# A half's last scores one product sooner on TensorE, in a kernel of a state-space mixer and a feed-forward layer

**Trace summary.** One profiled execution on the slowest core, in us unless ns is written; L12 is line 12 of the kernel. 1 busy time (PEld: TensorE's weight loads), 2 busy tenths in 40 slices (PEclk: granted clock), 3 DMA queues, 4 the chain that ended last, 5 costly groups with the idle time before them and its releaser, 6 DMA issues.

```text
span 903.5 us, 37522 instructions
## 1 busy us (share of the span) xinstructions
PE 692.1 (77%) x16880; PEld 532.4 (59%) x16880; DVE 807.9 (89%) x1589; ACT 479.5 (53%) x717; POOL 440.5 (49%) x578
## 2 busy tenths in 40 slices
PE   2257967977788768787698769876988779866887
PEld 1245655666566656565566556655665556655776
DVE  5667988999999999989999999999998999999612
ACT  2165665636483647456473638464744757353343
POOL 3000043493466554574448446665457444945450
PEclk9687997998899998999899989999798989986689
DMA  6022301221031101310022103110130102100000
GB/s 211 0 73 70 129 4 38 70 73 31 3 101 53 50 8 50 103 47 11 27 78 76 31 3 101 53 50 8 50 103 27 30 27 72 31 9 2 15 15 26
DMA packets 19152, 44.22 MB, mean 49 GB/s; under 512 B 3136, under 2 KB 9424, under 8 KB 18864
## 3 DMA queue, kind: packets, MB, share of 16 engines
q1 hardware_dynamic: 18992, 41.82, 14.2%
HBM read 39.13 MB, written 2.49 MB: 46 GB/s over the span
## 4 chain that ended last, share of the span: by engine, by line
PE 50%; DVE 23%; issue 10%; ACT 6%; POOL 4%; DMA 0%; POOLq 0%; ACTq 0%; DVEq 0%
PE ps L469 19%; PE ps L566 8%; PE ps L485 6%; DVE ps L1367 5%; DVE AB L1367 3%; POOL C L1157 3%; PE ps L406 3%; DVE rec_t L1325 3%; DVE ZS L1329 3%; DVE raw L1367 2%; PE ps L665 2%; DVE E L1408 2%; PE ps L505 2%; PE ps L649 2%; DVE rt L1344 1%
## 5 line engine op out<-in xcount | busy, mean ns | idle before, releaser
L469 PE MATMUL ps<-V,w_ring 128*128 128x256 f32 x1024 | 262.6, 404 | 34.7 <-ACT raw L905 19.9
L469 PEld LDWEIGHTS ps<-V,w_ring 128*128 128x128 f32 x1024 | 194.8, 199 | 78.7 <-issue 28.8
L1329 DVE TENSOR_TENSOR ZS<-ZS,rec_t 128x128 f32<-128x128 f32 x512 | 151.8, 335 | 0.0
L1325 DVE TENSOR_TENSOR rec_t<-AB,ZS 128x128 f32<-128x128 f32 x512 | 150.3, 332 | 0.3
L566 PE MATMUL ps<-C,raw 32*32 32x32 f32 x8192 | 97.8, 203 | 54.9 <-issue 40.4
L566 PEld LDWEIGHTS ps<-C,raw 32*32 32x32 f32 x8192 | 87.8, 114 | 77.5 <-issue 77.1
L895 ACT ACTIVATE sq<-ps 128x512 f32<-128x512 f32 x128 | 76.6, 599 | 102.5 <-PE ps L469 101.9
L1157 POOL TENSOR_TENSOR C<-AB,raw 128x1024 f32<-128x1024 f32 x32 | 75.6, 2388 | 75.4 <-DVE AB L1367 75.4
L1146 POOL TENSOR_TENSOR raw<-AB,E 128x1024 f32<-128x1024 f32 x16 | 38.1, 2384 | 106.0 <-DVE AB L1367 106.0
L905 ACT ACTIVATE raw<-ps 128x512 f32<-128x512 f32 x128 | 75.3, 594 | 17.1 <-POOL C L1157 8.8
L1367 DVE TENSOR_TENSOR ps<-raw,ps 128x1024 f32<-128x1024 f32 x64 | 78.2, 1222 | 6.3 <-PE ps L505 5.3
(11 more groups left out here) (180 smaller groups left out, 1370.5 us busy)
## 6 DMA issues: line engine op xcount, KB each, us to landing
w_ring<-in_w_bc SPq DMA_DIRECT2D x64, 512.0 KB, 3.4
x_scratch<-raw SPq DMA_DIRECT2D x1, 1024.0 KB, 3.9
xt<-in_x SPq DMA_DIRECT2D x8, 128.0 KB, 2.2
out_y<-xn_pad SPq DMA_DIRECT2D x8, 128.0 KB, 2.2
x<-x_scratch SPq DMA_DIRECT2D x7, 128.0 KB, 3.5
coef<-in_sel SPq DMA_DIRECT2D x1, 512.0 KB, 5.5
w_conv<-in_conv_w SPq DMA_DIRECT2D x1, 512.0 KB, 4.7
w_ring<-in_w SPq DMA_DIRECT2D x2, 256.0 KB, 2.8
```

What stands on the lines that cost most here:

```text
L469: mm = pe.matmul(ps[:, 6 + u % 2, TB * i:TB * i + TB], weights[:, half, P * g4:P * g4 + P], V[:, half, :], start=(half == 0), stop=(half = ...
L1325: dve.tensor_tensor(rec_t[:, gh], m, two_ways(ZS, *src, r), ALU.mult).then_inc(rec_m, 1)
L1329: dve.tensor_tensor(two_ways(ZS, *new, r), two_ways(ZS, *old, r), rec_t[:, gh], op).then_inc(rec_a, 1)
```

**Starting point.**

- time, median of 3 runs: 906.12 us (905.3 to 910.44)
- the profiled execution: its time, its span: 905.3 us, 903.5 us
- TensorE busy (matmuls; weight loads): 692.1 us (77%); 532.4 us (59%)
- VectorE busy: 807.9 us (89%)
- ScalarE busy: 479.5 us (53%)
- GpSimd busy: 440.5 us (49%)
- products, line 469: 262.6 us in 1024 records, 404 ns each
- scores, line 566: 97.8 us in 8192 records, 203 ns each
- granted TensorE clock, mean: 0.906 of full speed

**Reference program.**

```python
proj = einsum('btd,od->bto', layernorm(x), W_in)          # gate, value, dt and k per head
value = silu(conv(value_raw))                             # 4 taps
bc = einsum('bti,oi->bto', value, W_bc).reshape(..., H, 4, N)
bc = bc / (sqrt(sum(bc * bc, -1, keepdims=True)) + EPS)   # Bz, Bx, Cz, Cx
...
S = 1.0 / (1.0 + dt_t[..., None] * k_t[..., None] + (dt_t * dt_t)[..., None] * A)
z = S[..., None] * (z - dtE * A[None, :, :, None] * s + dtE * (Bz_t[..., None] * u_t[:, :, None, :]))
s = s + dtE * z + dtE * (Bx_t[..., None] * u_t[:, :, None, :])
y = einsum('bhn,bhnd->bhd', Cz_t, z) + einsum('bhn,bhnd->bhd', Cx_t, s)
...
x = x + einsum('bti,oi->bto', (y + skip * value) * silu(gate), W_out)
x = x + ffn(layernorm(x))
```

**Modification.** In `first_half`, part 1 of the previous block's second-half scores moves from behind the fourth product (index 3) to right behind part 0, part 2 from behind the fifth product and its sums to behind the fourth, and part 3 from behind the sixth to behind the fifth and its sums. The products with index 5 and 6 then stand together. The operations, their operands and every semaphore wait are the same; the programs of the other engines are not touched.

```diff
                 dt_inner(b)
                 if before:
                     scores(b - 1, 1, 0)
+                    scores(b - 1, 1, 1)
                 product(b, 1, 3)
                 if before:
-                    scores(b - 1, 1, 1)
+                    scores(b - 1, 1, 2)
                 product(b, 1, 4)
                 sums(b, 1, 1)
                 if before:
-                    scores(b - 1, 1, 2)
+                    scores(b - 1, 1, 3)
                 product(b, 1, 5)
-                if before:
-                    scores(b - 1, 1, 3)
                 product(b, 1, 6)
                 sums(b, 1, 2)
                 if before:
```

**After the run.** Run time stayed within half a per cent, up by 0.49%.

The changed kernel takes 912.43 us (median of 20 runs, 907.31 to 919.95) against 908.63 us (median of 20, 902.94 to 913.24) for the kernel before: a ratio of 1.0049, 95% interval 1.0025 to 1.0072. It is slower, by 3.8 us in the medians and 4.4 us in the means. The kernel before itself moved a little from one set of runs to the next: 906.12 us in the three runs known ahead, 908.63 here, 905.06 beside the experiments. The profiled execution has a span of 910.7 us, against 903.5.

A forecast was written before the change was run, and what follows sets the result against it. VectorE was taken to bound the kernel; mask waits gave 0.6 + 0.7 + 1.95, about 3.2 us, plus under a microsecond from TensorE, less what an unpredictable stall gives back: 903.0 us, range 898.5 to 908.5.

The forecast's parts named there:

- So the mask may start up to about 1.95 us sooner: VectorE's mask of a block's second half: last score part moves ahead of one 1.99 us product; 4.5 us over three blocks.
- nothing is to be had there: Mask in the other four of seven blocks: it came later than the scores, so no gain was expected.
- as busy as said: VectorE in the middle slices: 90 to 99% busy, with little idle time, so it bounds the kernel there.
- The wait of the seventh product for ScalarE's copy: TensorE's 0.71 us wait for the copy of the fifth product: would go, about 0.7 us per block.
- The strongest counter-case: Two score parts in a row: one more 1.98 us gap in each block, a third hidden, about 915 us; slower 0.14.

**Why the prediction was wrong.**

It forecast 903.0 us, a gain of some 3 us; the kernel became 0.49% slower (interval 0.25 to 0.72%), 4.4 us in the means. Of the 9.4 us between 903.0 and 912.43, 2.5 us are the kernel before itself, which took 906.12 us in the three runs known ahead and 908.63 in the twenty; the rest is the gain that did not come and the loss that did.

The main cause: TensorE's instructions did not come fast enough for two score parts in a row. A score part is 256 instructions (128 matmul records of 32 x 32 operands and as many weight loads) that run in 1.28 us, while the 16 KB packets that bring TensorE's instructions, some 256 in each (133 packets for 34,016 in the trace), start at least 3.29 us apart in the two traces. After every 256 instructions stands a boundary, and from one boundary to the next TensorE took 4.65 us in the kernel before, where a product stood between the two parts, and 4.63 in the changed kernel, where none did. The gap inside the second part grew from a mean of 1.32 to 3.23 us per block, and ended where it had ended before: the second part was complete 6.27 us after the start of the first, against 6.20 with a whole product in between. Before, that product (1.99 us) had run in time in which TensorE would have waited for instructions anyway. Taken out, it shortened nothing, and had to be run afterwards. With half of it put back between the two parts the gap fell to 2.09 us, and the second part still ended at 6.07.

The clock added to it. Behind the longer gap the granted clock was at the lower of its two levels (1.2 and 2.4 GHz) for most or all of the next 3 us in all seven blocks (0.50 to 0.65 in the mean), against three blocks before, and the product that follows took 3.00 to 3.78 us where it needs 1.99 at the full clock. In the kernel that left out half of the second part, the clock was low in just the three blocks that kept the gap, and in none of the other four. The Trainium skill (TensorE: Matmul & The Clock Gate, Part 1) says that the array's clock is set by how busy the engine has been of late; these rows agree.

The step that failed is "nothing else ahead of it changes. So the mask may start up to about 1.95 us sooner". The mask is VectorE's operation that waits for all four score parts. The step counted the products ahead of the last part as if each cost its own length, and let the gap of 1.98 us that TensorE's rows showed in the second part stand as it was. But the first two parts came to stand side by side, and the gap took up what the product left. The last part ended 15.75 us after the start of the first, against 15.08: later, with one product fewer ahead of it. So the waits in front of the mask went from 6.93 us in three blocks to 8.29 in seven, and TensorE arrived later at what comes behind: VectorE's waits of over 0.15 us between the first and the last block rose from 13.3 to 20.1 us in the two traces; but for 0.2 and 2.5 us of these the profile names TensorE as what ended them. That "nothing is to be had there", said of the four blocks without a wait, left out that something could be lost there: 0.48, 1.18, 1.30 and 0.59 us.

What held: VectorE was as busy as said, but for two middle slices of the page at 80 to 89% in place of 90 or more, and its waits decide here: 6.8 of the 7.2 us between the two spans are waits of its own. The wait of the seventh product for ScalarE's copy, 0.69 to 1.35 us per block, is gone. The strongest counter-case had the right mechanism: two parts in a row, more gaps. It put one more gap of 1.98 us in each block with a third of it hidden, 9.2 us in all and about 915 us. That 912.43 lies so near is in part luck, for the sum was made of other terms: the traces show 11.9 us more of gaps on TensorE over the seven blocks, counted from the first part to the third group of sums, 5.7 us of removed waits, and 4.4 us more of busy time, put down here to the clock. That is 10.6 us more on TensorE in all; the spans of the two profiled executions differ by 7.2 us, the means of the runs by 4.4.

That it was the pair and not the rest is shown both ways. With the pair alone and the later parts in their old places, the kernel took 920.67 us against 905.06, a ratio of 1.0141 (1.0090 to 1.0192). With the later parts moved and no pair, it took 907.0 us, 1.0012 (0.9980 to 1.0045). The second run also shows how little was to be had from the sooner last part: the gaps in it grew from a mean of 0.33 to 1.15 us, and in the six blocks without an odd gap early on it ended 0.46 us sooner in the mean, of the 1.95 forecast.

What stays open is how the loss divides between the gaps and the clock; no run kept the one without the other. Nor does a run take apart the 4.6 us from one boundary to the next, of which the packet itself is about 1 us and the time from its landing to the next matmul 1.2 to 1.5.

**What to carry to other kernels.**

Where an engine runs many tiny instructions, look at gaps that wait for "issue". If their place moves from one turn of the loop to the next by the loop's count of instructions, modulo a fixed number (here 256), they are gaps in the supply of instructions. A long instruction placed between two such boundaries is then free as long as the gap would be there anyway, and moving it away buys nothing. Before you count what an instruction costs in such a stretch, ask whether the distance between the boundaries would change without it; here it stayed at 4.6 us. Mix dense runs of small matmuls with long ones, and look at the granted clock behind a gap of some us, since a lower clock makes it cost more than its length.

**What the runs showed of the hardware.**

- The packets of the instruction queue are 16384 bytes and start at least 3.29 us apart in the traces of both kernels (3.24 in all six traces), while a score part uses up 256 instructions in 1.28 us; TensorE went on 1.2 to 1.5 us after such a packet had landed.
- The gaps stand at boundaries that come every 256 instructions of the stream. With 4176 instructions from block to block (16 times 256 and 80) the gap moved 40 matmuls and loads earlier each time; with 4048 (15 times 256 and 208) it moved 24 later. Leaving out 64 records took the gap whole (3.53 to 3.92 us) or left it out, but did not halve it.
- From one boundary to the next TensorE took about 4.6 us in the mean, whether it had 3.33 us of work there (4.65), 2.44 (4.53, with half a product) or 1.40 (4.63); single blocks took 3.67 to 5.67.
- In every block of the changed kernel the granted clock fell to its lower level within the gap of 2.34 to 3.88 us or at most 0.8 us after it, and the product of 1.99 us behind it took 3.00 to 3.78.
